# DLRM tower, one core: ten tables on chip instead of nine, with five and nine used by the first two units, and the layers of the last unit but one behind the last products

## The chip, the cores and the metric

One Trainium2 chip, one of its cores. The metric is the time of one execution on the device in microseconds. The engines are TensorE (PE in the profile, its weight loads PEld), VectorE (DVE), ScalarE (ACT), GpSimd (POOL) and SyncE (SP). They run side by side, each in the order of its own instruction list, and meet at semaphores.

## The reference, cut to what matters

For each of 2048 samples 26 ids select one row of 128 floats from each of 26 tables. Together with the dense features (field 0) these are 27 fields; all their pairwise dot products go through three dense layers.

```python
e  = stack([tbl_t[ids[:, t]] for t in range(26)], axis=1)          # (2048, 26, 128)
sd = einsum('bfd,bd->bf', e, dense);  ss = einsum('bfd,bgd->bfg', e, e)
z  = concatenate([dense, sd, ss[:, iu, ju]], axis=1)               # iu, ju: pairs f < g
h  = relu(concatenate([z, dense], axis=1) @ W_top1 + b_top1)       # 607 -> 512
h  = relu(h @ W_top2 + b_top2)                                     # 512 -> 256
y  = h @ W_top3                                                    # 256 -> 1
```

Twelve of the tables have 1000 rows, the others 1250, 12500 or 125000.

## The kernel before, in words

**Tiles and units.** The samples are 16 tiles of 128; two tiles are a unit of 256. For every tile the kernel needs `eT`, the fields with the 128 features on the partitions. It gets a field in one of two ways.

**Gathered tables (17).** POOL issues one indirect DMA for each table and tile (L342), which brings 128 rows into one place of the ring `rows` (40 places). TensorE transposes them in lots of up to four (`transpose_lot`, L528) into `turned`, and ACT copies the lot to `eT` (L442). Seventeen rows are four lots of four and one of one. Row number r of the whole run (17 per tile) waits until the lot of row r-40 was turned.

**Selected tables (9).** A table of 1000 rows lies on chip as 125 partitions x 8 cells, split into `table_hi` and `table_lo` (ACT, L429, and DVE, L369, from a raw copy that lies in buffers not yet in use). SP loads the unit's 256 ids for that table to all partitions (`ids_spread`, L237, ring of 4). DVE compares them with the row numbers of one cell (L363): one instruction makes the 0/1 matrix of one cell, four of them are a part, and the ring `onehot` holds three parts. TensorE does two matmuls for each cell (`select`, L515 and L517), 16 for a table and unit, and ACT copies the sum to `eT` (L452).

**Products and layers.** `multiply` (L545) makes the products of a quarter of a tile in 32 small matmuls; ACT or DVE copies them to `gram`. SP stores a tile's `gram` to DRAM (`store`, L263) and reads it back in the layout of the layers (`bring_back`, L272). `layer` is one of seven pieces of the dense layers of a job: four of the first (L562, L568), two of the second (L574), one of the third (L580). Jobs 0 to 6 are units 0 to 6; the last unit is two jobs, one for each tile.

**Order of the work.** All orders are written out by hand. First comes a start, in which unit 0 is selected and tile 0 transposed. Then come stages s = 1 to 16 of eight slots m each. In stage s TensorE multiplies tile s-1 (slots 0, 2, 4, 6), transposes the lots of tile s (`LOT_AT`), and selects a share of unit (s+1)//2 by `cells_before`: a unit is spread over an odd stage and the following even one, in 15 windows, so that 72 cells are 4.8 in a slot. `PIECE_AT` puts the seven pieces of a job into the slots; those of unit 6 stand in slots 5 to 7 of stage 15. The queue of SP has, for stage s, the loads of `ids_spread`, then `store(s-1)` and `bring_back(s-1)`; in an odd stage the loads are those of tables 3 to 7 of the unit, in an even one that of table 8 and those of tables 0 to 2 of the next unit. Each waits until DVE is through with the ids four loads before. DVE makes parts so that they are up to three ahead of what TensorE uses (`parts_by`). Before stage 1 DVE also waits for all weights (`w_in`, L404) and adds the two halves that meet the dense features (L405).

Of the kernel before, what the change touches and what calls it, by code (L numbers as in the profile page):

```python
# [12 lines left out]
P = 128  # L13
# [19 lines left out]
SELECTED = [7, 12, 13, 18, 20, 22, 23, 24, 25]  # L33
GATHERED = [t for t in range(TABLES) if t not in SELECTED]
NS, NG = len(SELECTED), len(GATHERED)
# [3 lines left out]

FIELD_OF = {t: 1 + n for n, t in enumerate(GATHERED + SELECTED)}  # L40
FIRST_SELECTED = 1 + NG

LOTS = [list(range(n, min(n + 4, NG))) for n in range(0, NG, 4)]
NL = len(LOTS)

SLOTS = 8
LOT_AT = {0: 0, 2: 1, 3: 2, 5: 3, 6: 4}
PART = 4
PARTS = NS * CELLS // PART
UNIT_CELLS = NS * CELLS  # L50
WINDOW = 2 * SLOTS - 1

ROWS_RING = 40
# [12 lines left out]
def cells_before(w):  # L66

    return min(UNIT_CELLS, UNIT_CELLS * w // WINDOW)


def parts_by(w):

    return min(PARTS, cells_before(w) // PART + PARTS_RING)

# [5 lines left out]

PIECE_AT = {}
# [3 lines left out]
for _p, _m in enumerate([5, 5, 6, 6, 7, 7, 7]):  # L85
    PIECE_AT.setdefault((TILES - 1, _m), []).append((UNITS - 2, _p))
# [31 lines left out]
def pair_order():  # L118

    field = [0] + [1 + t for t in GATHERED + SELECTED]  # L120
# [14 lines left out]
def dlrm_tower(nc, xT_in, ids_rows, ids_cols, tables, W_top1, b_top1, W_top2, b_top2, W_top3, out):  # L135
    N1, N2 = W_top1.shape[1], W_top2.shape[1]
    assert N1 == L1 * P and N2 == L2 * P and W_top1.shape[0] == 2 * P + PAIRS
    assert all(tables[t].shape[0] == SELECTED_ROWS == CP * CELLS for t in SELECTED)
# [3 lines left out]
    with ExitStack() as ctx:  # L142
# [6 lines left out]
        def sem(name):  # L149
# [27 lines left out]
        RAWS = 6  # L177
        raws = [eT[:, 2:4, :, :, :].rearrange("p t q i f -> p (t q i f)")[:, k * CELLS * P:(k + 1) * CELLS * P]
                for k in range(RAWS)]
# [51 lines left out]
        def _(sp):  # L231
            def load_spread(i):

                u, k = divmod(i, NS)
                if i >= IDS_RING:
                    sp.wait_ge(parts_made, 2 * (i - IDS_RING) + 2)
                sp.dma_start(ids_spread[:, i % IDS_RING, :],  # L237
                             ids_rows[k:k + 1, u * UNIT:(u + 1) * UNIT].partition_broadcast(P))\
                  .then_inc(spread_in[i % IDS_RING], 16)

            def load_table(k):
                if k >= RAWS:
                    sp.wait_ge(table_hi_ready, k - RAWS + 1)
                    sp.wait_ge(table_lo_ready, k - RAWS + 1)
                raw = raws[k % RAWS]
                flat = tables[SELECTED[k]].rearrange("(p c) d -> p (c d)", p=CP)
                sp.dma_start(raw[0:112, :], flat[0:112, :]).then_inc(raw_in[k], 16)
                sp.dma_start(raw[112:CP, :], flat[112:CP, :]).then_inc(raw_in[k], 16)
# [29 lines left out]
            load_spread(0)  # L278
            load_table(0)
            load_spread(1)  # L280
            load_table(1)
            load_spread(2)
            load_spread(3)
            load_table(2)
            load_x(0)
            for k in range(3, NS):
                load_table(k)
                load_spread(k + 1)
            load_x(1)
            load_spread(NS + 1)  # L290
            load_spread(NS + 2)
# [14 lines left out]
            for s in range(1, TILES + 1):  # L306
                if s % 2 == 1 and X_RING <= (s + 3) // 2 < UNITS:
                    load_x((s + 3) // 2)
                u = (s + 1) // 2
                if s % 2 == 1 and u < UNITS:  # L310
                    for k in range(3, NS - 1):
                        load_spread(NS * u + k)
                elif s % 2 == 0 and u < UNITS:
                    load_spread(NS * u + NS - 1)
                    if u + 1 < UNITS:
                        for k in range(3):
                            load_spread(NS * (u + 1) + k)
                store(s - 1)
                bring_back(s - 1)
# [5 lines left out]
        @block.gpsimd  # L325
        def _(pool):
            nc.gpsimd.iota(row_int[:, :], pattern=[[1, CELLS]], base=0, channel_multiplier=CELLS)\
              .then_inc(row_int_ready, 1)
            nc.gpsimd.memset(ident[:, :], 0.0).then_inc(ident_clear, 1)
            pool.wait_ge(ident_clear, 1)  # L330
            nc.gpsimd.affine_select(out=ident[:, :], in_=ident[:, :], compare_op=ALU.not_equal, fill=1.0,
                                    base=0, pattern=[[-1, P]], channel_multiplier=1).then_inc(ident_ready, 1)
            pool.wait_ge(ids_in, 16)
            for T in range(TILES):
                for n, lot in enumerate(LOTS):
                    for j in lot:
                        at = T * NG + j
                        if at >= ROWS_RING:

                            old = at - ROWS_RING  # L340
                            pool.wait_ge(lots_turned, NL * (old // NG) + (old % NG) // 4 + 1)
                        nc.gpsimd.indirect_dma_start(  # L342
                            out=rows[:, at % ROWS_RING, :], out_offset=None, in_=tables[GATHERED[j]],
                            in_offset=bass.IndirectOffsetOnAxis(
                                ap=ids[:, T, GATHERED[j]:GATHERED[j] + 1], axis=0),
                        ).then_inc(landed[T % 3][n], 16)

        @block.vector
        def _(dve):
# [4 lines left out]
            def make_part(u, h):  # L354

                i, at = NS * u + h // 2, PARTS * u + h
                if h % 2 == 0:
                    dve.wait_ge(spread_in[i % IDS_RING], 16 * (i // IDS_RING + 1))
                if at >= PARTS_RING:
                    dve.wait_ge(parts_used, at - PARTS_RING + 1)  # L360
                for j in range(PART):
                    c = PART * (h % 2) + j
# [35 lines left out]
            for k in range(NS):  # L398
                lower_part(k)
                make_part(0, 2 * k)  # L400
                make_part(0, 2 * k + 1)
            for h in range(PARTS_RING):
                make_part(1, h)
# [4 lines left out]
            for s in range(1, TILES + 1):  # L408
                for m in range(SLOTS):
# [3 lines left out]
                    if u < UNITS and 0 < w < WINDOW:  # L413
                        for h in range(parts_by(w - 1), parts_by(w)):
                            make_part(u, h)
# [10 lines left out]
        def _(act):  # L426
# [10 lines left out]
            def copy_lot(T, n):  # L437
                L, f0, k = NL * T + n, 1 + LOTS[n][0], len(LOTS[n])
# [7 lines left out]
            def copy_chosen(u, k):  # L446

                i, t = NS * u + k, 2 * u % ET_RING
                if k == 0:
                    free(2 * u + 1)  # L450
                act.wait_ge(parts_used, (CELLS // PART) * (i + 1))
                nc.scalar.copy(eT[:, t:t + 2, :, :, FIRST_SELECTED + k].rearrange("p t q i -> p t i q"),  # L452
# [25 lines left out]
            for k in range(NS):  # L478
                if k + 2 < NS:
                    upper_part(k + 2)  # L480
                copy_chosen(0, k)
                if k in EARLY_LOTS:
                    copy_lot(0, EARLY_LOTS[k])
            copy_dense(0)

            for s in range(1, TILES + 1):
                for m in range(SLOTS):
                    if m % 2 == 0 and copier(s - 1, m // 2) == 1:
                        copy_products(s - 1, m // 2)
                    if s < TILES and m in LOT_AT:  # L490
                        copy_lot(s, LOT_AT[m])
                    u, w = window_of(s, m)
                    if u < UNITS and w < WINDOW:
                        for k in range(cells_before(w) // CELLS, cells_before(w + 1) // CELLS):
                            copy_chosen(u, k)
# [4 lines left out]
        def _(pe):  # L500
            def select(u, cells):

                for q in cells:
                    k, c = divmod(q, CELLS)
                    i, at = NS * u + k, PARTS * u + q // PART
                    if c == 0:
                        if u == 0:
# [14 lines left out]
            def transpose_lot(T, n):  # L522
                L, lot = NL * T + n, LOTS[n]
                pe.wait_ge(landed[T % 3][n], 16 * len(lot) * (T // 3 + 1))
                if L >= 2:
                    pe.wait_ge(lots_out, L - 1)
                for k, j in enumerate(lot):
                    last = nc.tensor.transpose(turned[L % 2][:, k, :], rows[:, (T * NG + j) % ROWS_RING, :], ident[:, :])  # L528
                last.then_inc(lots_turned, 1)

            def multiply(T, m):

                at = T * BATCHES + m
                if m == 0:
                    pe.wait_ge(lots_out, NL * (T + 1))
                    pe.wait_ge(chosen_out, NS * (T // 2 + 1))
# [52 lines left out]
            for k in range(NS):  # L589
                select(0, range(k * CELLS, (k + 1) * CELLS))  # L590
                if k in EARLY_LOTS:
                    transpose_lot(0, EARLY_LOTS[k])

            for s in range(1, TILES + 1):
                for m in range(SLOTS):
                    if m % 2 == 0:
                        multiply(s - 1, m // 2)
                    if s < TILES and m in LOT_AT:
                        transpose_lot(s, LOT_AT[m])
                    u, w = window_of(s, m)  # L600
                    if u < UNITS and w < WINDOW:
                        select(u, range(cells_before(w), cells_before(w + 1)))
# [10 lines left out]
EARLY_LOTS = {1: 0, 3: 1, 4: 2, 6: 3, 7: 4}  # L613
# [23 lines left out]
```

## Time and profile before

| | us |
|---|---|
| three timed runs | 391.15, 391.60, 392.38 (median 391.6) |
| profiled execution | 390.98, of which span 389.1 |
| busy in the span | PE 347.7, PEld 316.6, DVE 218.1, ACT 153.3, POOL 259.3 |

The span runs from the first to the last instruction of the profiled execution. Busy time leaves out issue, branch and semaphore instructions; POOL's gaps between two indirect DMAs are such time. The profile names a granted TensorE clock for a stretch as a share of 2.4 GHz.

### The profile page before, as it was taken

How to read it: one execution, taken by the hardware profiler on the slowest of the kernel's cores; microseconds unless marked ns; L12 is line 12 of the kernel's file. 1: busy time of each engine (PE TensorE's matmuls, PEld its weight loads, DVE VectorE, ACT ScalarE, POOL GpSimd, SP SyncE). 2: the span in 40 equal slices, each digit the busy share in tenths (PEclk: the TensorE clock that was granted, in tenths of full speed). 3: DMA queues.
4: the chain of work that ended last, by engine and by line, in shares of the span. 5: the costliest groups of instructions: out<-in, count | busy, mean ns of one | idle time of the engine just before them, and what ended most of it. 6: DMA issues, size and time to landing. Idle time of an engine off the chain costs nothing.

```text
span 389.1 us, 9743 instructions
## 1 busy us (share of the span) xinstructions
PE 347.7 (89%) x3976; PEld 316.6 (81%) x3976; DVE 218.1 (56%) x656; ACT 153.3 (39%) x228; POOL 259.3 (67%) x279
## 2 busy tenths in 40 slices
PE   2676759989899999999999999999999999979856
PEld 1675649978799889988998999888998999957856
DVE  1999846663754756555574586285656557312311
ACT  2255425555245453435344534454334533320100
POOL 5777777777777777777777777777777777730000
PEclk9989988999999999999999999999999999989988
DMA  7999873553653565545654464346554763412110
GB/s 180 226 222 225 188 174 90 110 127 94 135 113 84 114 120 119 112 90 110 139 119 86 111 143 116 73 105 128 114 113 91 97 134 86 86 52 39 37 38 1
DMA packets 75921, 44.17 MB, mean 114 GB/s; under 512 B 53298, under 2 KB 69794, under 8 KB 75878
## 3 DMA queue, kind: packets, MB, share of 16 engines
q1 hardware_dynamic: 67174, 25.72, 33.8%
q0 software_dynamic: 8704, 17.84, 18.3%
q8 instruction: 31, 0.51, 0.5%
q14 instruction: 12, 0.10, 0.1%
HBM read 37.78 MB, written 5.76 MB: 112 GB/s over the span
## 4 chain that ended last, share of the span: by engine, by line
PE 67%; DMA 13%; DVE 9%; SPq 7%; issue 3%; ACT 1%; DVEq 0%; ACTq 0%
PE chosen_ps L515 15%; PE chosen_ps L517 13%; PE product L545 12%; PE layer_ps L568 10%; DVE onehot L363 7%; PE layer_ps L574 6%; PE turned L528 6%; DMA gram_dram<-gram 3%; DMA ids_spread<-in_ids_rows 3%; PE layer_ps L562 3%; DMA b<-in_b_top 3%; DMA eT<-in_tbl 3%; SPq L263 2%; SPq L272 2%; PE layer_ps L580 1%
## 5 line engine op out<-in xcount | busy, mean ns | idle before, releaser
L342 POOL DMA_INDIRECT rows<-in_tbl,ids x272 | 258.5, 950 | 84.5 <-issue 75.3
L363 DVE TENSOR_SCALAR onehot<-ids_spread,row_of 128x256 fp32r<-128x256 int32 x576 | 180.1, 383 | 41.0 <-DMA ids_spread<-in_ids_rows 29.6
L515 PE MATMUL chosen_ps<-onehot,table_hi 125*128 125x256 f32 x576 | 157.5, 307 | 25.1 <-DVE onehot L363 24.8
L517 PE MATMUL chosen_ps<-onehot,table_lo 125*128 125x256 f32 x576 | 145.6, 286 | 0.0
L515 PEld LDWEIGHTS chosen_ps<-onehot,table_hi 125*128 125x128 f32 x576 | 112.8, 196 | 31.5 <-issue 16.1
L517 PEld LDWEIGHTS chosen_ps<-onehot,table_lo 125*128 125x128 f32 x576 | 112.5, 195 | 0.3
L471 ACT COPY gram<-product 118x416 f32<-118x416 f32 x58 | 53.4, 921 | 85.3 <-PE product L545 82.3
L442 ACT COPY eT<-turned 128x512 f32<-128x512 f32 (+1 forms) x80 | 52.4, 655 | 62.3 <-PE turned L528 62.3
L545 PE MATMUL product<-eT 128*54 128x52 f32 x2048 | 64.9, 217 | 2.3 <-ACT eT L460 1.3
L545 PEld LDWEIGHTS product<-eT 128*54 128x54 f32 x2048 | 57.0, 131 | 11.9 <-issue 4.2
L452 ACT COPY eT<-chosen_ps 128x256 f32<-128x256 f32 x72 | 46.0, 639 | 42.0 <-PE chosen_ps L517 41.9
L568 PE MATMUL layer_ps<-pairs,w1p 117*128 117x256 f32 (+1 forms) x216 | 51.2, 377 | 4.5 <-DMA pairs<-gram_dram 4.5
L568 PEld LDWEIGHTS layer_ps<-pairs,w1p 117*128 117x128 f32 x216 | 40.7, 208 | 10.4 <-DMA pairs<-gram_dram 3.6
L528 PE MATMUL turned<-ident,rows 128*128 128x128 f32 x272 | 46.5, 287 | 2.4 <-DMA rows<-in_tbl,ids 2.4
L389 DVE TENSOR_SCALAR h1T<-layer_ps,b 128x256 f32<-128x256 f32 (+1 forms) x36 | 16.3, 452 | 54.5 <-PE layer_ps L568 54.5
L528 PEld LDWEIGHTS turned<-ident,rows 128*128 128x128 f32 x272 | 31.8, 143 | 7.2 <-DMA rows<-in_tbl,ids 2.8
L392 DVE TENSOR_SCALAR h2T<-layer_ps,b 128x256 f32<-128x256 f32 (+1 forms) x18 | 8.2, 454 | 46.6 <-PE layer_ps L574 46.6
L574 PE MATMUL layer_ps<-h1T,w 128*128 128x256 f32 (+1 forms) x144 | 30.4, 357 | 1.7 <-DVE h1T L389 1.7
L574 PEld LDWEIGHTS layer_ps<-h1T,w 128*128 128x128 f32 x144 | 24.0, 190 | 4.7 <-DVE h1T L389 2.4
L562 PE MATMUL layer_ps<-xT,w1d 128*128 128x256 f32 (+1 forms) x72 | 21.2, 378 | 0.0
L429 ACT CAST table_hi<-eT 125x1024 fp32r<-125x1024 f32 x9 | 9.4, 1048 | 22.2 <-DMA eT<-in_tbl 22.2
L369 DVE TENSOR_TENSOR table_lo<-eT,table_hi 125x1024 fp32r<-125x1024 f32 x9 | 11.2, 1244 | 8.6 <-ACT table_hi L429 8.6
(18 smaller groups left out, 47.2 us busy)
## 6 DMA issues: line engine op xcount, KB each, us to landing
ids_spread<-in_ids_rows SPq DMA_DIRECT2D x72, 128.0 KB
gram_dram<-gram SPq DMA_DIRECT2D x64, 87.8 KB
rows<-in_tbl,ids POOLq DMA_INDIRECT x272
eT<-in_tbl SPq DMA_DIRECT2D x9, 448.0 KB
pairs<-gram_dram SPq DMA_DIRECT2D x32, 58.5 KB
xT<-in_xT SPq DMA_DIRECT2D x8, 128.0 KB, 4.4
pairs<-gram_dram SPq DMA_DIRECT2D x16, 45.5 KB
w1p<-in_W_top SPq DMA_DIRECT2D x1, 702.0 KB
```

The lines of the kernel that those rows point to most:

```text
L342: nc.gpsimd.indirect_dma_start(out=rows[:, at % ROWS_RING, :], out_offset=None, in_=tables[GATHERED[j]], in_offset=bass.IndirectOffsetOnAx ...
L363: made = nc.vector.tensor_scalar(onehot[:, at % PARTS_RING, j, :], ids_spread[:, i % IDS_RING, :], row_of[:, c:c + 1], None, ALU.is_equal)
L442: nc.scalar.copy(eT[:, T % ET_RING, :, :, f0:f0 + k].rearrange("p q i f -> p i q f"), turned[L % 2][:, 0:k, :].rearrange("p f (i q) -> p i ...
L452: nc.scalar.copy(eT[:, t:t + 2, :, :, FIRST_SELECTED + k].rearrange("p t q i -> p t i q"), chosen_ps[i % 2][:, 0:UNIT].rearrange("p (t i q ...
L471: nc.scalar.copy(gram[0:USED, T % 2, :, :, m * BATCH:(m + 1) * BATCH].rearrange("p i g k -> p k (i g)"), product[m % 2][0:USED, 0:BATCH * ...
L515: nc.tensor.matmul(chosen_ps[i % 2][:, 0:UNIT], table_hi[0:CP, k, c, :], hot, start=(c == 0), stop=False)
L517: last = nc.tensor.matmul(chosen_ps[i % 2][:, 0:UNIT], table_lo[0:CP, k, c, :], hot, start=False, stop=(c == CELLS - 1))
L528: last = nc.tensor.transpose(turned[L % 2][:, k, :], rows[:, (T * NG + j) % ROWS_RING, :], ident[:, :])
L545: last = nc.tensor.matmul(product[m % 2][half * HALF:half * HALF + PAIR * FIELDS, k * PAIR * COLS:(k + 1) * PAIR * COLS], eT[:, T % ET_RIN ...
L562: nc.tensor.matmul(bank[:, 0:n], w1d[:, p * P:(p + 1) * P], xT[:, u % X_RING, first:first + n], start=True, stop=False)
L568: last = nc.tensor.matmul(bank[:, 0:n], w1p[0:PC, c, p * P:(p + 1) * P], pairs[0:PC, u % 2, c, first:first + n], start=False, stop=(c == C ...
L574: last = nc.tensor.matmul(bank[:, 0:n], w2[:, c, (p - L1) * P:(p - L1 + 1) * P], h1T[:, c, first:first + n], start=(c == 0), stop=(c == L1 ...
```

## The change

- `CHOICE` lists ten tables that are kept on chip, table 6 being the new one. `PER_UNIT` says how many of them a unit selects: unit 0 the first five, unit 1 nine, units 2 to 7 ten. The others are gathered: 21 for each tile of unit 0, 17 for unit 1, 16 for the rest. The fields stand in `eT` in one fixed order.
- Lots follow from that: six for tiles 0 and 1, five for tiles 2 and 3, four for the rest, in the slots that `LOT_AT` gives.
- `HEAD`: the first 16 cells (two tables) of unit 1 are selected in the start; the remaining 56 are spread over stages 1 and 2.
- The ring `rows` has 28 places for 40. The raw tables lie in `gram`, `pairs` and `h1T` (five places for six), and the loads of the weights, two of which go to `h1T`, wait for the tenth `table_lo`.
- The order of SP's loads in the start changes, and each unit's loads of ids follow its number of tables.
- The seven pieces of unit 6 stand behind the last product (stage 16, slot 7) instead of in stage 15.

```diff
-SELECTED = [7, 12, 13, 18, 20, 22, 23, 24, 25]
+CHOICE = [25, 24, 23, 22, 20, 18, 13, 12, 7, 6]
+PER_UNIT = [5, 9] + [10] * 6
-LOT_AT = {0: 0, 2: 1, 3: 2, 5: 3, 6: 4}
+LOT_AT = {4: [0, 2, 4, 6], 5: [0, 2, 3, 5, 6], 6: [0, 1, 3, 4, 6, 7]}
+HEAD = {1: 2 * CELLS}
-ROWS_RING = 40
+ROWS_RING = 28
-def cells_before(w):
-    return min(UNIT_CELLS, UNIT_CELLS * w // WINDOW)
+def cells_before(u, w):
+    head = HEAD.get(u, 0)
+    return min(PER_UNIT[u] * CELLS, head + (PER_UNIT[u] * CELLS - head) * w // WINDOW)
-for _p, _m in enumerate([5, 5, 6, 6, 7, 7, 7]):
-    PIECE_AT.setdefault((TILES - 1, _m), []).append((UNITS - 2, _p))
+for _p in range(PIECES):
+    PIECE_AT.setdefault((TILES, SLOTS - 1), []).append((UNITS - 2, _p))
...
+            load_table(8)
+            load_spread(1, 2)
+            load_table(9)
             load_x(1)
-            load_spread(NS + 1)
-            load_spread(NS + 2)
+            load_spread(1, 3)
+            sp.wait_ge(table_lo_ready, NS)
             sp.dma_start(w1x[:, 0, :], W_top1[0:P, :]).then_inc(w_in, 16)
...
                 if s % 2 == 1 and u < UNITS:
-                    for k in range(3, NS - 1):
-                        load_spread(NS * u + k)
+                    for k in range(4 if u == 1 else 3, min(PER_UNIT[u], 8)):
+                        load_spread(u, k)
                 elif s % 2 == 0 and u < UNITS:
-                    load_spread(NS * u + NS - 1)
+                    for k in range(8, PER_UNIT[u]):
+                        load_spread(u, k)
                     if u + 1 < UNITS:
                         for k in range(3):
-                            load_spread(NS * (u + 1) + k)
+                            load_spread(u + 1, k)
                 store(s - 1)
                 bring_back(s - 1)
...
+            for k in range(HEAD[1] // CELLS):
+                select(1, range(k * CELLS, (k + 1) * CELLS))
+                transpose_lot(0, 4 + k)
```

## Rows read from the trace of the kernel before

**Rows 1.** The page, part 1: busy time, share of the span, instructions.

```profile
PE 347.7 (89%) x3976; PEld 316.6 (81%) x3976; DVE 218.1 (56%) x656; ACT 153.3 (39%) x228; POOL 259.3 (67%) x279
```

**Rows 2.** Windows: stretch, length, then busy us of each engine, granted clock, DMA share, GB/s.

```profile
84.53:106.34 21.81, 19.26 (x238) 17.50 (x238) 10.96 (x36) 9.26 (x14) 16.33 (x19) 1.00 0.50 114
127.64:148.06 20.42, 20.14 (x247) 18.48 (x246) 14.16 (x47) 9.24 (x14) 15.54 (x17) 1.00 0.64 123
337.11:361.77 24.66, 20.66 (x210) 16.85 (x209) 5.29 (x10) 4.63 (x7) 5.66 (x6) 0.93 0.29 56
377.00:381.00 4.00, 4.00 (x19) 4.00 (x20) 0.70 (x2) 0.00 (x0) 0.00 (x0) 0.50 0.00 0
```

**Rows 3.** Timeline of POOL (start, length, instruction, idle before) and TensorE's last awaited lot.

```profile
3.44 1.10 POOL L342 DMA_INDIRECT rows<-in_tbl,ids  x1 [1.88 <-DMA ids<-in_ids_cols]
...
91.18 0.94 POOL L342 DMA_INDIRECT rows<-in_tbl,ids  x1 [0.30 <-issue]
...
342.34 0.94 POOL L342 DMA_INDIRECT rows<-in_tbl,ids  x1 [0.30 <-PE turned L528]
...
345.05 0.79 PE L528 MATMUL turned<-ident,rows 128*128 128x128 f32 x4 [1.83 <-DMA rows<-in_tbl,ids]
```

**Rows 4.** Timeline of TensorE in stage 7, from its first product on.

```profile
169.36 1.01 PE L545 MATMUL product<-eT 128*54 128x52 f32 x32
...
173.49 0.28 PE L515 MATMUL chosen_ps<-onehot,table_hi 125*128 125x256 f32 x1
...
173.73 0.28 PE L515 MATMUL chosen_ps<-onehot,table_hi 125*128 125x256 f32 x1
...
181.13 0.60 PE L562 MATMUL layer_ps<-xT,w1d 128*128 128x256 f32 x2
...
182.86 0.60 PE L528 MATMUL turned<-ident,rows 128*128 128x128 f32 x4
```

**Rows 5.** Timelines of SP and DVE in the same stage, and stage 6's last product.

```profile
165.24 1.01 PE L545 MATMUL product<-eT 128*54 128x52 f32 x32
...
177.96 2.30 SPq L237 DMA_DIRECT2D ids_spread<-in_ids_rows  x2
...
182.17 1.28 DVE L363 TENSOR_SCALAR onehot<-ids_spread,row_of 128x256 fp32r<-128x256 int32 x4 [4.13 <-DMA ids_spread<-in_ids_rows]
```

**Rows 6.** Timelines of ACT, SP, DVE and TensorE at the end of the start.

```profile
37.45 1.05 ACT L429 CAST table_hi<-eT 125x1024 fp32r<-125x1024 f32 x1 [1.61 <-DMA eT<-in_tbl]
...
39.92 0.43 SPq L292 DMA_DIRECT2D h1T<-in_W_top  x1
...
45.81 1.01 PE L545 MATMUL product<-eT 128*54 128x52 f32 x32 [1.28 <-ACT eT L460]
...
54.38 0.69 DVE L405 TENSOR_TENSOR w1d<-h1T 128x512 f32<-128x512 f32 x1 [7.37 <-DMA b<-in_b_top]
...
56.31 0.58 PE L515 MATMUL chosen_ps<-onehot,table_hi 125*128 125x256 f32 x1 [4.51 <-DVE onehot L363]
```

**Rows 7.** Timeline of TensorE in stage 3, slots 3 and 4.

```profile
90.83 0.60 PE L528 MATMUL turned<-ident,rows 128*128 128x128 f32 x4
...
96.27 1.53 PE L568 MATMUL layer_ps<-pairs,w1p 117*128 117x256 f32 x6 [0.88 <-DMA pairs<-gram_dram]
...
99.91 0.36 PE L515 MATMUL chosen_ps<-onehot,table_hi 125*128 125x256 f32 x1 [1.67 <-DVE onehot L363]
```

**Rows 8.** Timelines of TensorE, SP and DVE at the end.

```profile
365.60 0.49 PE L562 MATMUL layer_ps<-xT,w1d 128*128 128x128 f32 x2
...
366.63 3.27 SPq L263 DMA_DIRECT2D gram_dram<-gram  x4
...
373.14 0.16 DVE L396 COPY y_all<-layer_ps 128x1 f32<-128x1 f32 x1 [0.76 <-PE layer_ps L580]
...
376.80 1.65 PE L568 MATMUL layer_ps<-pairs,w1p 117*128 117x128 f32 x6 [3.37 <-DMA pairs<-gram_dram]
...
387.06 0.16 DVE L396 COPY y_all<-layer_ps 128x1 f32<-128x1 f32 x1 [0.76 <-PE layer_ps L580]
```

More of the change, by code:

```diff
@@ L30 @@
 USED = HALF + PAIR * FIELDS
-SELECTED = [7, 12, 13, 18, 20, 22, 23, 24, 25]
-GATHERED = [t for t in range(TABLES) if t not in SELECTED]
-NS, NG = len(SELECTED), len(GATHERED)
+CHOICE = [25, 24, 23, 22, 20, 18, 13, 12, 7, 6]
+PER_UNIT = [5, 9] + [10] * 6
+NS = len(CHOICE)
 SELECTED_ROWS = 1000
@@ L38, with gathered, lots @@
 CP = SELECTED_ROWS // CELLS
[L40 to L44, printed above, removed]
+TABLE_OF = [None] + [t for t in range(TABLES) if t not in CHOICE] + CHOICE[::-1]
+def gathered(T):
+    return TABLES - PER_UNIT[T // 2]
+def lots(T):
+    return [list(range(f, min(f + 4, gathered(T) + 1))) for f in range(1, gathered(T) + 1, 4)]
+FIRST_ROW = [sum(gathered(t) for t in range(T)) for T in range(TILES + 1)]
+FIRST_LOT = [sum(len(lots(t)) for t in range(T)) for T in range(TILES + 1)]
+LOT_OF_ROW = [FIRST_LOT[T] + n for T in range(TILES) for n, lot in enumerate(lots(T)) for f in lot]
+NL = max(len(lots(T)) for T in range(TILES))
+FIRST_SPREAD = [sum(PER_UNIT[:u]) for u in range(UNITS + 1)]
 SLOTS = 8
-LOT_AT = {0: 0, 2: 1, 3: 2, 5: 3, 6: 4}
+LOT_AT = {4: [0, 2, 4, 6], 5: [0, 2, 3, 5, 6], 6: [0, 1, 3, 4, 6, 7]}
 PART = 4
-PARTS = NS * CELLS // PART
-UNIT_CELLS = NS * CELLS
+TABLE_PARTS = CELLS // PART
 WINDOW = 2 * SLOTS - 1
-ROWS_RING = 40
+HEAD = {1: 2 * CELLS}
+ROWS_RING = 28
 ET_RING = 4
@@ L118, in pair_order @@
 def pair_order():
-    field = [0] + [1 + t for t in GATHERED + SELECTED]
+    field = [0] + [1 + t for t in TABLE_OF[1:]]
     order = []
@@ L137, in dlrm_tower @@
     assert N1 == L1 * P and N2 == L2 * P and W_top1.shape[0] == 2 * P + PAIRS
-    assert all(tables[t].shape[0] == SELECTED_ROWS == CP * CELLS for t in SELECTED)
+    assert all(tables[t].shape[0] == SELECTED_ROWS == CP * CELLS for t in CHOICE)
     out_v = out.rearrange("(p t) o -> p (t o)", p=P)
@@ L173, in dlrm_tower @@
         y_all = sb("y_all", [P, TILES])
-        RAWS = 6
-        raws = [eT[:, 2:4, :, :, :].rearrange("p t q i f -> p (t q i f)")[:, k * CELLS * P:(k + 1) * CELLS * P]
-                for k in range(RAWS)]
+        raws = [flat[:, k * CELLS * P:(k + 1) * CELLS * P] for flat, count in (
+                    (gram[:, :, :, :, :].rearrange("p b i g q -> p (b i g q)"), 3),
+                    (pairs[:, :, :, :].rearrange("p b c s -> p (b c s)"), 1),
+                    (h1T[:, :, :].rearrange("p c s -> p (c s)"), 1)) for k in range(count)]
+        RAWS = len(raws)
         w1x = h1T[:, :, :].rearrange("p c s -> p (c s)").rearrange("p (h n) -> p h n", h=2)
@@ L334, in _ @@
             for T in range(TILES):
[L335 to L337 removed]
+                for n, lot in enumerate(lots(T)):
+                    for f in lot:
+                        at = FIRST_ROW[T] + f - 1
                         if at >= ROWS_RING:
[L340 to L341 removed]
+                            pool.wait_ge(lots_turned, LOT_OF_ROW[at - ROWS_RING] + 1)
                         nc.gpsimd.indirect_dma_start(
[L343 removed]
+                            out=rows[:, at % ROWS_RING, :], out_offset=None, in_=tables[TABLE_OF[f]],
                             in_offset=bass.IndirectOffsetOnAxis(
[L345 removed]
+                                ap=ids[:, T, TABLE_OF[f]:TABLE_OF[f] + 1], axis=0),
                         ).then_inc(landed[T % 3][n], 16)
@@ L396, in layer @@
                     nc.vector.tensor_copy(y_all[:, T:T + n // P], bank[:, 0:n // P]).then_inc(layer_out, 1)
-            for k in range(NS):
+            make_part(0, 0)
+            make_part(0, 1)
+            lower_part(0)
+            for k in range(1, PER_UNIT[0]):
                 lower_part(k)
@@ L401, in _ @@
                 make_part(0, 2 * k + 1)
-            for h in range(PARTS_RING):
-                make_part(1, h)
+            lower_part(5)
+            make_part(1, 0)
+            make_part(1, 1)
+            lower_part(6)
+            make_part(1, 2)
+            make_part(1, 3)
+            lower_part(7)
+            make_part(1, 4)
+            lower_part(8)
+            make_part(1, 5)
+            lower_part(9)
+            make_part(1, 6)
             dve.wait_ge(w_in, 16 * WEIGHTS)
@@ L413, in _ @@
                     if u < UNITS and 0 < w < WINDOW:
-                        for h in range(parts_by(w - 1), parts_by(w)):
+                        for h in range(parts_by(u, w - 1), parts_by(u, w)):
                             make_part(u, h)
@@ L477, in _ @@
             upper_part(1)
-            for k in range(NS):
-                if k + 2 < NS:
-                    upper_part(k + 2)
+            for k in range(PER_UNIT[0]):
+                upper_part(k + 2)
                 copy_chosen(0, k)
@@ L483, in _ @@
                     copy_lot(0, EARLY_LOTS[k])
+            for k in range(HEAD[1] // CELLS):
+                upper_part(PER_UNIT[0] + 2 + k)
+                copy_chosen(1, k)
+                copy_lot(0, 4 + k)
+            for k in range(PER_UNIT[0] + 2 + HEAD[1] // CELLS, NS):
+                upper_part(k)
             copy_dense(0)
@@ L522, in transpose_lot @@
             def transpose_lot(T, n):
-                L, lot = NL * T + n, LOTS[n]
-                pe.wait_ge(landed[T % 3][n], 16 * len(lot) * (T // 3 + 1))
+                L, lot = FIRST_LOT[T] + n, lots(T)[n]
+                pe.wait_ge(landed[T % 3][n], 16 * sum(len(lots(t)[n]) for t in range(T % 3, T + 1, 3) if n < len(lots(t))))
                 if L >= 2:
                     pe.wait_ge(lots_out, L - 1)
-                for k, j in enumerate(lot):
-                    last = nc.tensor.transpose(turned[L % 2][:, k, :], rows[:, (T * NG + j) % ROWS_RING, :], ident[:, :])
+                for k, f in enumerate(lot):
+                    last = nc.tensor.transpose(turned[L % 2][:, k, :], rows[:, (FIRST_ROW[T] + f - 1) % ROWS_RING, :],
+                                               ident[:, :])
                 last.then_inc(lots_turned, 1)
@@ L588, in _ @@
                     nc.tensor.transpose(bank[:, k * P:(k + 1) * P], ident[:, :], ident[:, :])
-            for k in range(NS):
+            for k in range(PER_UNIT[0]):
                 select(0, range(k * CELLS, (k + 1) * CELLS))
@@ L592, in _ @@
                     transpose_lot(0, EARLY_LOTS[k])
+            for k in range(HEAD[1] // CELLS):
+                select(1, range(k * CELLS, (k + 1) * CELLS))
+                transpose_lot(0, 4 + k)
             for s in range(1, TILES + 1):
```

72 lines of the change are left out of this document (40 added, 32 removed).

## The prediction, made before the changed kernel ran

> **What bounds the kernel now.** I read the page's busy times first, then windows cut at the stages, then the waits, last the timelines of POOL, TensorE and SP. TensorE is busy 347.7 of 389.1 us [rows 1], and by stages it is full: 20.14 of 20.42 us in stage 5, at full clock [rows 2]. So the middle is bound by TensorE's own work. It is slack in three places: before 56 us, in stages 1 to 3, and from stage 15 on (20.66 of 24.66 us, then waits for the round trip of `gram` through DRAM).
>
> The second thing to see is POOL. It issues row 0 at 3.44, row 70 at 91.18 and row 270 at 342.34 [rows 3]: (342.34 - 3.44) / 270 = 1.255 us each, with the same step all the way, so it is never held up. 17 rows are 21.3 us for a tile, against stages of 20.4 to 21.8 us [rows 2]: gathers are as long as the stages, and at the end they decide. Row 270 was issued at 342.34 and TensorE went on with its lot at 345.05, 2.7 us later, after a wait of 1.83 us.
>
> The third is SP's order. In an odd stage the ids of table 3 are loaded only after `bring_back` of the tile before. In stage 7 the load is issued at 177.96, DVE starts at 182.17 (DMA about 4.2 us) and has the part at 183.45 [rows 5]. The stage began at 169.36, and TensorE, after the lot at 182.86 (0.4 us), reaches that part's first cell (cell 24) at about 183.25 [rows 4]: the slack is nothing.
>
> **The change, part by part.** Times are those of the profiled execution; it took 390.98 us for a span of 389.1 (1.9 more), 0.6 below the median of the runs, 391.6.
>
> *Prices.* A cell is 173.73 - 173.49 = 0.24 us of TensorE, eight cells 1.9 us [rows 4]. A transposed row costs about 0.1 us (lot of four 0.4). POOL saves 1.255 us for each row not gathered. In all there are 592 cells for 576 and 268 rows for 272, so TensorE's whole work grows by only 16 x 0.24 - 0.4 = 3.4 us. What counts is where the work stands.
>
> *Start.* Ten tables must land instead of nine, but with five loads of ids for unit 0 instead of nine. The bytes that SP moves up to the last table are 9 x 0.51 + 10 x 0.13 + 0.34 = 6.3 MB before, 10 x 0.51 + 8 x 0.13 + 0.34 = 6.5 MB after, so the last table, converted at 37.45 before [rows 6], comes 1 to 3 us later, and stage 1 can begin when it is converted and the dense features are copied: about 40.5 us, 5 earlier than the 45.8 of before [rows 6]. That gain meets the weights: their loads began at 39.92 and DVE had them at 54.38 [rows 6], 14.5 us. Now they wait for the tenth `table_lo`, about 41.4, so they come at about 56; behind that wait stand all further parts, so TensorE goes on at about 57.5, where it went on at 56.3 [rows 6]. It then stands at cell 28 of unit 1 instead of cell 12 (the head and four slots), but has 524 cells ahead instead of 492: 32 x 0.24 = +7.6 us. Bounds for the weights: 53 us (less competition) and 59 us.
>
> *Rows for tiles 2 and 3.* The first four tiles take 21 + 21 + 17 + 17 = 76 gathers for 68. In stage 3, slot 3, TensorE needs row 70 (the 12th of tile 3); before, that slot needed row 62. Row 70 is issued at 91.18 whatever TensorE does [rows 3] and lands 2.7 to 4.2 us later: I take 94.5. TensorE passed that lot at 90.83 before [rows 7]; by the resume above it would be there at about 91.5, so it waits some 3 us, and this date absorbs whatever the start gives or takes up to these 3 us. From that lot to stage 4 it was 106.34 - 90.83 = 15.5 us with 2.55 us of waits (0.88 for pairs and 1.67 for a part [rows 7]), which are now hidden by the wait for the row. So stage 4 begins at 94.5 + 12.95 + two cells 0.5 = 108, before 106.34: +1.7.
>
> *Stages 4 to 14, ten tables.* Unit 2 has 4 cells more from here and units 3 to 7 eight each: 44 x 0.238 = +10.5 us. The eleven lots of one row fall away: 11 x 0.09 = -1.0. With 5.33 cells a slot instead of 4.8, cell 24 comes in slot 4 ahead of that slot's layer piece (181.13 to 182.86, 1.73 us) and ahead of the lot of slot 5 (0.4): 2.1 us sooner, 11.75 us after the stage begins. The load of ids hangs on the last product of the stage before: 165.24 to 183.45 is 18.2 us, in stages 5 to 13 between 17.5 and 19.0, mean 18.1. From that product to the next stage it was 169.36 - 165.24 = 4.1 us; a lot of four instead of one and one more cell make it 4.7. So the part is there 13.4 us after the stage begins, and TensorE waits 1.6 us in each odd stage, where it waited 0.2 on the mean: five stages x 1.4 = +7.0. Bounds: 0 (the load comes as soon as the quickest one, below) and 2.2 us a stage. Stage 15 begins at 337.11 + 1.7 + 10.5 - 1.0 + 7.0 = 355.3 [rows 2].
>
> The loads for the even stages (tables 8 and 9) go 6 us into the stage, 1 us before they are needed, so I cost them at nothing; if they are late, below 1 us a stage. The shorter ring costs nothing: row r waits for row r-28, 35 us of gathers earlier, and TensorE falls behind POOL by only 2.5 us a tile.
>
> *End.* Stages 15 and 16 now hold only products, lots and one layer piece. Eight products of 0.94 us with lots and copies come to 11.0 us, against 28.5 from 337.11 to the last product before [rows 2, 8]. Then job 6: four pieces of 1.73 us, 3.5 us for the second layer, 0.95 for the third and two waits for DVE of 0.85: 13.1. Job 7 from 365.60 to its copy at 373.14 is 7.5 us, 7.4 to the next job's first instruction. Job 8 took from 376.80 to 387.06, 10.3 us, with the clock granted at 0.50 between 377 and 381 [rows 2, 8]; it comes right behind job 7 with no pause, so I take 7.5 at full clock. Then 2.1 us to the end of the span. Sum from stage 15: 11.0 + 13.1 + 7.4 + 7.5 + 2.0 = 41.0 us, before 389.1 - 337.11 = 52.0: -11.0. The last tile's round trip (366.63 to 376.80, 10.2 us) is hidden: `store(15)` has to wait on SP until `bring_back(14)` is issued, 16.7 us after stage 15 begins, and its pairs are there at 27, before job 8 needs them at 31.5. After the change the rows of tile 15 are long there.
>
> *Sum.* 389.1 + 1.7 + 10.5 - 1.0 + 7.0 - 11.0 = 396.3; + 1.9 = 398.2 for the execution, + 0.6 = 398.8 against the median. The tail and the start can each be some 2 us off.
>
> One rule on the disputed load. The Trainium skill, DMA: Bandwidth & Descriptors, Anatomy of one DMA, fits a transfer as about 2.0 us plus its bytes over 436 GB/s (for the GpSimd path), an estimate of 2.3 us for 131 KB. By it the wait in the odd stages would be gone and the result near 391; the traced 4.2 us, with other transfers beside it, speak against that.
>
> **The rivals.**
>
> A: *the loads of ids come early enough.* If the DMA takes 2.5 us instead of 4.2 and SP is freed a little sooner, there being fewer gathers beside it, the odd stages wait as before: 398.8 - 7.0 = 391.8, no change. For it: the load behind `bring_back` in stage 2 was there in 3 us. Against: in all five odd stages from 5 to 13 it took 4.1 us or more, and four loads are issued at once.
>
> B, on the other side: *gathers, not TensorE, set the pace.* The place is stages 4 to 15. If TensorE's fullness is in truth waiting that the profile shows as busy, 16 rows a tile make a stage 20.1 us. The last lot (row 267) is then there at 345.05 - 3 x 1.255 = 341.3 and is turned 5.9 us into stage 15; the end is 41.0 - 5.9 later, 376.4, or 379 as a median. It decides if a stage of unit 3 is under 21 us. Against it: stages full at full clock, and waits for rows only twice, at the end.
>
> C: *the start is worse.* If the weights come after 59 us, the 3 us of cover in stage 3 are used up, and further waits for parts follow in stages 1 and 2, since fewer cells stand between `bring_back` and the next part: 3 to 6 us more, 402 to 405.
>
> D: *the end doesn't shrink*: job 6 behind the last product only takes the place of the waits, and the clock stays low at the end. Then 5 to 6 us more, 404. Against: TensorE has no pause there, and it got full clock for job 7 before.
>
> **How the numbers follow.** Forecast 0.67 (394.5 to 402), A 0.13, B 0.05, C 0.09, D 0.06. The predicted time is the forecast's, 398.7. The measurement tells about 0.3% (1.2 us) from no change. Faster by more than that: B, a third of A and a little more for a start that gives more than I see, 0.11; within it: a third of A and the forecast's fringe, 0.08; slower 0.81. The range is 391.5 to 403.5; the likeliest case alone is 394.5 to 402.
>
> **What would show it.** Stage 1's first product near 40.5, DVE's `w1d` near 56, the lot of stage 3's slot 3 near 94.5 with a wait for `rows`; stages 4, 6, 8 near 22 us, stages 5, 7, 9 near 23 with a wait for the one-hot part of 1 to 2 us at cell 24; stage 15 near 355; no wait for pairs and full clock after the last product. I am wrong if even stages stay at 21.3 us, if stage 15 begins before 350, or if the span from stage 15 to the end is over 44 us.

## The result, and the profile after

The changed kernel took 408.6 us (median of four runs, 406.36 to 410.91), against 391.6: ratio 1.043 with an interval of 1.035 to 1.052. Forecast was 398.7, in a range of 391.5 to 403.5. The side was right, the size was not: 17 us slower where 7 were forecast. The profiled execution took 410.91 us with a span of 409.1, the longest of the four. Against the medians the forecast is 9.9 us short, against this execution 12.8 us (409.1 of span for 396.3); the stages below can only be read from this one. Executions of one kernel lie up to 2% apart; the medians below take in all of them, the ratios only those within 1.5% of the kernel's fastest.

The first part of the page of the changed kernel answers to [rows 1]:

```profile
PE 353.4 (86%) x4004; PEld 321.5 (79%) x4004; DVE 222.6 (54%) x673; ACT 151.2 (37%) x221; POOL 257.3 (63%) x275
```

TensorE has 5.7 us more work, where 3.4 were worked out; the rest may be the lower clock behind the waits, which was not measured by itself. The span has 20 us more, so most of the loss is waiting. By windows, TensorE's idle time from stage 1 to stage 4 is 20.0 us against 8.4 before, from stage 4 to stage 15 it is 10.9 against 2.7, and from stage 15 to the end 6.5 against 11.8. The stages, by their first product (us; the forecast named a date for some of them only):

| | stage 1 | 2 | 3 | 4 | 5 | 7 | 9 | 11 | 13 | 15 | end |
|---|---|---|---|---|---|---|---|---|---|---|---|
| before | 45.8 | 68.5 | 84.5 | 106.3 | 127.6 | 169.4 | 211.3 | 252.8 | 295.5 | 337.1 | 389.1 |
| forecast | 40.5 | | | 108 | | | | | | 355.3 | 396.3 |
| after | 40.9 | 63.0 | 87.3 | 115.0 | 138.0 | 183.6 | 229.3 | 274.7 | 322.6 | 367.6 | 409.1 |

The excess of 12.8 us over the forecast is 7 us by stage 4, 5.3 from there to stage 15 and 0.5 at the end. Windows of stages 2 and 3, of 3.7 us after a wait in stage 11, and of the end (columns as in [rows 2]):

```profile
63.00:87.33 24.33, 14.42 (x201) 13.18 (x200) 9.48 (x32) 8.92 (x13) 18.46 (x20) 0.86 0.40 97
87.33:114.95 27.62, 23.30 (x245) 20.75 (x245) 12.30 (x39) 9.69 (x15) 20.92 (x23) 0.88 0.49 102
288.45:292.16 3.71, 3.71 (x13) 3.12 (x14) 1.10 (x4) 0.00 (x0) 2.63 (x3) 0.64 0.61 121
367.56:409.10 41.54, 34.99 (x441) 31.36 (x440) 11.75 (x27) 5.90 (x8) 0.00 (x0) 1.00 0.21 38
```

Stage 2 has 14.4 us of work in 24.3. The waits of TensorE in those two stages of over 1.2 us, bar one of 1.23 at 69.42, and the last product of stage 2 (84.34), from its timeline:

```profile
78.26 1.11 PE L581 MATMUL turned<-ident,rows 128*128 128x128 f32 x4 [7.24 <-DMA rows<-in_tbl,ids]
...
84.34 1.01 PE L599 MATMUL product<-eT 128*54 128x52 f32 x32
...
95.64 0.66 PE L581 MATMUL turned<-ident,rows 128*128 128x128 f32 x4 [1.24 <-DMA rows<-in_tbl,ids]
...
102.36 0.55 PE L568 MATMUL chosen_ps<-onehot,table_hi 125*128 125x256 f32 x1 [3.01 <-DVE onehot L397]
```

The 7.24 us are for the third lot of tile 2, whose last row is row 53. POOL issued it at 71.81, so it took 6.4 us to be there, where the forecast had 2.7 to 4.2 for row 70:

```profile
71.81 0.94 POOL L376 DMA_INDIRECT rows<-in_tbl,ids  x1 [0.30 <-issue]
```

The lot at 95.64 has row 70, forecast for 94.5. The wait at 102.36, for a part, is one of the two that the forecast had called hidden. SP and DVE around it:

```profile
86.35 3.60 SPq L289 DMA_DIRECT2D gram_dram<-gram  x4
94.17 1.94 SPq L298 DMA_DIRECT2D pairs<-gram_dram  x3
96.93 6.88 SPq L263 DMA_DIRECT2D ids_spread<-in_ids_rows  x5
...
100.85 2.61 DVE L397 TENSOR_SCALAR onehot<-ids_spread,row_of 128x256 fp32r<-128x256 int32 x8 [6.12 <-DMA ids_spread<-in_ids_rows]
```

### The profile page after: what moved, and what is told of

It is laid out like the page before. It is cut to its first block, busy times and chain, and to the rows that moved or that the text cites. A ratio compares the mean times of both kernels' runs of the same rounds, so it can differ in the third digit from the quotient of the medians.

```text
span 409.1 us, 9806 instructions
## 1 busy us (share of the span) xinstructions
PE 353.4 (86%) x4004; PEld 321.5 (79%) x4004; DVE 222.6 (54%) x673; ACT 151.2 (37%) x221; POOL 257.3 (63%) x275
## 4 chain that ended last, share of the span: by engine, by line
PE 56%; DMA 16%; DVE 9%; SPq 7%; issue 7%; POOL 2%; ACT 2%; DVEq 0%; ACTq 0%
PE layer_ps L622 11%; PE chosen_ps L568 11%; PE chosen_ps L570 10%; PE product L599 9%; DVE onehot L397 7%; DMA ids_spread<-in_ids_rows 6%; PE layer_ps L628 6%; PE turned L581 5%; DMA gram_dram<-gram 4%; PE layer_ps L616 4%; SPq L298 3%; SPq L289 2%; DMA rows<-in_tbl,ids 2%; POOL rows L376 2%; DMA b<-in_b_top 2%
## 5 line engine op out<-in xcount | busy, mean ns | idle before, releaser
L397 DVE TENSOR_SCALAR onehot<-ids_spread,row_of 128x256 fp32r<-128x256 int32 x592 | 182.7, 379 | 49.5 <-DMA ids_spread<-in_ids_rows 29.3
L568 PE MATMUL chosen_ps<-onehot,table_hi 125*128 125x256 f32 x592 | 165.3, 312 | 22.4 <-DVE onehot L397 16.4
L570 PE MATMUL chosen_ps<-onehot,table_lo 125*128 125x256 f32 x592 | 150.7, 288 | 0.0
L568 PEld LDWEIGHTS chosen_ps<-onehot,table_hi 125*128 125x128 f32 x592 | 116.5, 197 | 28.8 <-issue 16.8
L570 PEld LDWEIGHTS chosen_ps<-onehot,table_lo 125*128 125x128 f32 x592 | 116.7, 197 | 0.8
L489 ACT COPY eT<-turned 128x512 f32<-128x512 f32 (+1 forms) x70 | 49.3, 705 | 40.2 <-PE turned L581 40.2
L581 PEld LDWEIGHTS turned<-ident,rows 128*128 128x128 f32 x268 | 29.6, 146 | 27.8 <-DMA rows<-in_tbl,ids 24.6
L616 PEld LDWEIGHTS layer_ps<-xT,w1d 128*128 128x128 f32 x72 | 11.6, 196 | 0.2
L476 ACT CAST table_hi<-gram 125x1024 fp32r<-125x1024 f32 x6 | 6.3, 1048 | 9.8 <-DMA gram<-in_tbl 9.8
```

Source lines behind the costliest of these rows:

```text
L489: nc.scalar.copy(eT[:, T % ET_RING, :, :, f0:f0 + k].rearrange("p q i f -> p i q f"), turned[L % 2][:, 0:k, :].rearrange("p f (i q) -> p i ...
L568: nc.tensor.matmul(chosen_ps[i % 2][:, 0:UNIT], table_hi[0:CP, k, c, :], hot, start=(c == 0), stop=False)
L570: last = nc.tensor.matmul(chosen_ps[i % 2][:, 0:UNIT], table_lo[0:CP, k, c, :], hot, start=False, stop=(c == CELLS - 1))
L616: nc.tensor.matmul(bank[:, 0:n], w1d[:, p * P:(p + 1) * P], xT[:, u % X_RING, first:first + n], start=True, stop=False)
```

## The experiments

All ratios are against the kernel before, run beside them on the same chip. The changed kernel was measured once, with 1.043 (1.035 to 1.052) against its own runs of before, and not again beside the experiments. The intervals of runs 4, 6, 8 and 9 overlap with that one, so what an edit did is read first from the stages in its trace.

**1. Only the layers moved, in the kernel before.**

```diff
-for _p, _m in enumerate([5, 5, 6, 6, 7, 7, 7]):
-    PIECE_AT.setdefault((TILES - 1, _m), []).append((UNITS - 2, _p))
+for _p in range(PIECES):
+    PIECE_AT.setdefault((TILES, SLOTS - 1), []).append((UNITS - 2, _p))
```

> The kernel before with one edit: the seven layer pieces of unit 6 stand behind the last product. Theory (the end gains by itself, the tables cost): rows 268 to 271 still decide when stage 15 can go on, so the last product ends near 352 instead of 365.6, then 13.1 + 7.4 + 7.5 us of layers at full clock and 2 us to the end: span near 382, 7 us faster, ratio 0.98. Rival (the end does not shrink, the layers only fill the waits): span 388 to 389, no change.

386.43 us, ratio 0.990 (0.987 to 0.994): faster, by half of what was expected. Its timeline of TensorE near the end:

```profile
345.40 1.11 PE L528 MATMUL turned<-ident,rows 128*128 128x128 f32 x4 [2.85 <-DMA rows<-in_tbl,ids]
346.45 1.74 PE L545 MATMUL product<-eT 128*54 128x52 f32 x32
```

The layers start at 354.0, two us later than reckoned: after the wait for the last rows the next product takes 1.74 us instead of 1.01. The rows decide there; from the first layer to the end the clock is 1.00.

**2. The layers put back, in the changed kernel.** The same edit the other way round.

> The changed kernel with the layer pieces of unit 6 put back into stage 15. Theory: the end from stage 15 on grows from 41.5 us to 47 to 50 (no wait for rows as there was before, but the round trip of the last tile is open again and the clock falls): 6 to 8 us slower than the changed kernel, 413 to 418 us. Rival (the layers behind the last product are part of the loss): 400 to 405.

417.49 us, ratio 1.068 (1.061 to 1.076), 9 to 10 us slower than the changed kernel. The rival falls: the move gains, and more where the rows no longer decide.

**3. Eight gathers fewer.**

```diff
+def brought(T):
+    return gathered(T) - (SKIPPED if T < 2 else 0)        # SKIPPED = 4
...
                     for f in lot:
+                        if f > brought(T):
+                            continue
```

> The changed kernel without the last four gathers of tile 0 and of tile 1: those fields are transposed from four rows that are there already, so eight gathers are left out and every later row is issued 10 us earlier. All other work is the same. Theory (late rows in stages 1 to 3 cost): the waits for rows of stages 2 and 3 (68 to 96 us) go, stage 4 begins near 105 to 107 instead of 115, 8 to 10 us faster than the changed kernel, about 399. Rival (the loads of ids behind bring_back set these stages anyway): at most 2 to 3 us faster.

This kernel leaves out the last four gathers of tiles 0 and 1 and transposes rows that are there already in their place, so its output is not the reference's. 404.35 us (399.82 to 407.72), ratio 1.028 (1.022 to 1.034): 4 us faster than the changed kernel by the medians, 6 by the ratios, less than the 8 to 10 of the theory. Its windows of stages 2 and 3:

```profile
64.10:82.10 18.00, 14.44 (x200) 13.33 (x200) 9.17 (x32) 8.43 (x13) 13.43 (x16) 0.91 0.52 111
82.10:107.80 25.70, 21.63 (x245) 19.79 (x245) 12.04 (x39) 9.56 (x15) 19.60 (x21) 0.93 0.52 107
```

The same work as in the changed kernel in stage 2 (14.4 us) in 18.0 us instead of 24.3; stage 4 begins at 107.8 instead of 115.0. Stage 3 is little shorter: with no wait for rows left, TensorE waits 4.07 us at 96.60 for a part. In it the ids decide, as the next run shows.

**4. Five places for ids, table 3 ahead of `bring_back`.**

```diff
-ROWS_RING = 28
+ROWS_RING = 26
-IDS_RING = 4
+IDS_RING = 5
-                    for k in range(4 if u == 1 else 3, min(PER_UNIT[u], 8)):
+                    for k in range(4, min(PER_UNIT[u], 9)):
...
-                    for k in range(8, PER_UNIT[u]):
+                    for k in range(9, PER_UNIT[u]):
                         load_spread(u, k)
                     if u + 1 < UNITS:
-                        for k in range(3):
+                        for k in range(4):
```

> The changed kernel with five places for ids instead of four (and 26 places for rows instead of 28), so that table 3's ids are loaded ahead of store and bring_back and not behind them. Theory (the load behind bring_back costs an odd stage about 1 us and stage 3 three): the waits at cell 24 go in stages 3 to 13, 6 to 8 us faster than the changed kernel, about 401. Rival (TensorE's work and not the wait makes the stages longer, or another wait comes in its place): less than 2 us faster; even stages stay at 23 us with their wait of 0.8 us under both.

403.05 us, ratio 1.033 (1.029 to 1.037): 4 us faster than the changed kernel by the ratios, 5.5 by the medians, where 6 to 8 were expected. Its windows of stages 3, 9 and 10:

```profile
90.20:111.30 21.10, 20.17 (x245) 18.48 (x245) 12.11 (x40) 9.73 (x15) 15.92 (x18) 1.00 0.62 110
...
223.50:244.80 21.30, 20.99 (x253) 19.38 (x252) 15.60 (x51) 9.08 (x14) 16.07 (x17) 1.00 0.65 119
244.80:268.00 23.20, 22.40 (x255) 20.42 (x254) 11.69 (x37) 9.11 (x14) 17.54 (x19) 1.00 0.52 103
```

Stage 3 takes 21.1 us instead of 27.6, odd stages 21.1 to 21.3 instead of 21.9 to 24.8, even ones 23.2 as in the changed kernel. Stage 2 stays at 24.7: the rows are not helped.

**5. Nine tables from unit 1 on.** `PER_UNIT = [5] + [9] * 7`.

> The changed kernel with PER_UNIT = [5] + [9] * 7: units 2 to 7 select nine tables and gather 17 rows a tile, as before; the tenth table is still loaded and split in the start but not used. Theory (the tenth table costs a unit 3.8 us of TensorE's time: 1.9 of work, the rest waits for parts, and the gathers it saves give nothing back): stages 5 to 14 take 20.4 and 21.3 us again, the 280 gathers then set the end (last rows near 356), span near 393, 395 in all, 13 us faster than the changed kernel. Rival (the stages are long for another reason, the order of fields or the loads of ids): 404 or more.

396.05 us, ratio 1.014 (1.009 to 1.018), as expected: even stages 21.3 us, odd ones from stage 5 on 20.3 to 22.3, and at the end TensorE waits for the last lot of four of 280 gathers:

```profile
355.85 1.11 PE L581 MATMUL turned<-ident,rows 128*128 128x128 f32 x4 [3.45 <-DMA rows<-in_tbl,ids]
```

**6. Unit 0 with nine tables and the old start.** `PER_UNIT = [9, 9] + [10] * 6`, no head.

> The changed kernel with unit 0 selecting nine tables and no head for unit 1, in the order of start of the kernel before: PER_UNIT = [9, 9] + [10] * 6, 17 rows for each of the first four tiles. Theory (the 21 rows of tiles 0 and 1 cost 8 to 9 us by stage 4 and give nothing lasting): stage 1 begins near 47 instead of 41, stage 4 at 107 to 109 instead of 115; 400 to 402. Rival (the short start is worth its gathers; the late rows come from the bandwidth taken by other transfers): stage 4 at 114 or later, 408 or more.

404.02 us, ratio 1.034 (1.028 to 1.040), some 4 us faster than the changed kernel. Stage 1 begins at 43.5, stage 4 at 109.1, and TensorE waits for rows nowhere. It lies between the two expectations: stage 2 shrinks to 16.5 us, but stage 3 keeps 26.6, now with waits for parts alone (3.61 us at 96.52).

**7. The kernel before, layers last and five places for ids.**

> The kernel before with the layers of unit 6 behind the last product and with five places for ids, table 3's loaded ahead of bring_back. With nine tables TensorE reaches cell 24 just when the part is there, so the fifth place takes away waits of 0.2 to 0.4 us a stage and the occasional one of 1 to 2 us: 384 to 386, 1 to 2 us faster than without it, if gathers (POOL near 345) don't hold the end; if they do, no change against 386.4.

384.64 us, ratio 0.984 (0.980 to 0.988), within the 384 to 386 expected. Run 1, without the fifth place, has 0.990 (0.987 to 0.994); the intervals just touch, so a gain of about 0.6% is likely and no more.

**8. Parts made one whole part earlier.**

```diff
-    return min(PER_UNIT[u] * TABLE_PARTS, cells_before(u, w) // PART + PARTS_RING)
+    return min(PER_UNIT[u] * TABLE_PARTS, (cells_before(u, w) + PART - 1) // PART + PARTS_RING)
```

> The changed kernel with DVE making parts by the next whole part instead of the last (cells_before rounded up), so that the part for a slot's last cells is made ahead of the layer's ReLU of the slot before. Theory: the wait of 0.7 to 0.8 us in each even stage goes, 4 to 5 us faster than the changed kernel; odd stages still wait for the ids. Rival: DVE then comes late with the ReLU or waits for its ring, and nothing is won.

402.88 us, ratio 1.029 (1.023 to 1.036), 5 to 6 us faster than the changed kernel. Its windows of stages 9 and 10, the wait gone from the even stage:

```profile
224.40:247.60 23.20, 21.20 (x255) 19.44 (x254) 15.94 (x50) 9.02 (x14) 17.47 (x19) 1.00 0.61 115
247.60:269.70 22.10, 22.10 (x253) 20.34 (x252) 11.55 (x38) 9.07 (x14) 16.86 (x18) 1.00 0.46 105
```

The odd stages still wait for ids, in stages 5, 7, 9 and 11 longer than in the changed kernel (1.11, 1.85, 1.61 and 2.33 us against 0.83, 1.14, 0.85 and 1.86), so part of the gain is lost again there, for a reason that no run shows.

**9. The weights for `w1d` on their own semaphore.** DVE waits for two of the seven weight loads instead of all.

> The changed kernel with the two halves for w1d on a semaphore of their own: DVE goes on when these two have landed (they are the first issued, near 47) and waits for the other weights only ahead of the first ReLU. DVE's stop of 8.9 us goes. Theory (in stages 1 to 3 the rows decide, lot 2 of tile 1 is turned at 52 anyway, and row 70 has its date): 1 to 3 us faster than the changed kernel. Rival (the weights hold the start): 6 us or more faster.

406.26 us, ratio 1.039 (1.031 to 1.047): 2 us by the medians, within the spread of the two kernels' runs. DVE's stop falls from 8.9 to 2.1 us, but after one part DVE stops again, for ids:

```profile
52.82 2.33 DVE L398 TENSOR_SCALAR onehot<-ids_spread,row_of 128x256 fp32r<-128x256 int32 x8 [5.72 <-DMA ids_spread<-in_ids_rows]
```

Their loads stand behind the weights in SP's list (47.21), and in the changed kernel DVE goes on with its parts at 52.78. Stage 2 begins at 64.3 (63.0 in the changed kernel), stage 4 at 111.5 (115.0). So the wait for the weights alone held nothing; what a start is worth in which ids and weights are both earlier, this run doesn't show.

**10. Both repairs of the waits for parts (4 and 8).**

> The changed kernel with both repairs of the waits for parts: five places for ids, and parts made one whole part earlier. Theory (two separate waits, 1.0 to 1.2 us in an odd stage and 1.0 in an even one, beside 1.9 us of plain work for the tenth table): odd stages 21.3, even stages 22.1, their sum 43.4 = 41.7 + 1.9 - 0.2; about 9 us faster than the changed kernel, 399, still 2% slower than the kernel before. Rival (one wait only moves into the other): 403, as each alone.

398.14 us, ratio 1.022 (1.015 to 1.028). Windows of stages 9 and 10, of its shortest execution (393.51; the other four took 397.9 to 399.9):

```profile
219.82:241.12 21.30, 21.00 (x255) 19.43 (x256) 15.84 (x51) 9.15 (x14) 16.12 (x18) 1.00 0.63 121
241.12:263.22 22.10, 22.10 (x255) 20.34 (x255) 11.37 (x37) 9.03 (x14) 16.92 (x18) 1.00 0.48 105
```

Together 43.4 us, the number that was expected. The two waits have separate causes, and neither edit takes away the other's. From stage 4 to stage 15 the traces have 252.6 us in the changed kernel, 245.2 with the fifth place, 249.2 with earlier parts and 239.4 with both.

**11 and 12. What helped, put together.** Layers last, unit 0 with nine tables, 4, 8 and 9; in 11 the last four units have ten tables, in 12 none.

> A version that takes what helped: layers of unit 6 behind the last product, unit 0 with nine tables, five places for ids, parts made earlier, the two halves of w1d on their own semaphore, and PER_UNIT = [9] * 4 + [10] * 4. By stage 4 TensorE is near 98, units 4 to 7 add 4 x 1.7 us, stage 15 begins near 336, and the 264 gathers end near 335: span 377 to 379, ratio 0.97. Rival (rows or waits for parts hold it where they held the others): 384, no better than the kernel before with two of these edits.

> The same with PER_UNIT = [9] * 8, so 272 gathers. Theory: TensorE is ready for stage 15 near 328, but row 270 lands near 345, so the end is where it was with gathers deciding, span 382 to 383; the ten tables of the last four units are then worth 4 to 5 us although each costs TensorE 1.7 us. Rival (gathers have slack): faster than e11 by 5 us or more.

11 took 382.71 us, ratio 0.980 (0.973 to 0.986); 12 took 384.36, ratio 0.984 (0.978 to 0.990). Both beat the kernel before and the changed one. Both went against part of what was expected: stages 1 and 2 shrink to 15.3 us each (DVE's stop for the weights is gone), then stage 3 grows to 25.1 and 29.3, so part of the gain is given back to the rows (waits of 2.71 us for them in both, and in 12 one of 4.48 at 96.8), and 11 reaches stage 15 at 339.6 instead of 336, with a span of 381.2 instead of 377 to 379. In 12 stage 15 begins at 340.4, not near 328, so it did not make the comparison that it was meant for. That ten tables in the last units are worth 4 to 5 us is not confirmed: 1.7 us lie between the medians, and the intervals overlap.

## Why the prediction was wrong in size

**Start.** Stage 1 at 40.5: it was 40.9. The weights at 56: they were there at 52.05, 10.2 us after the first was issued instead of 14.5. This sizing error did not matter: in run 9 DVE has its two weight loads at 45.2, and only one of its parts comes sooner.

**Rows for tiles 2 and 3, the step that failed.** Its date held within 1.1 us, in part by luck: row 70 was forecast for 94.5 and turned at 95.64. The 91.18 that it was worked out from is row 69 in the trace before; row 70 is at 92.42 there, and at 93.15 after the change, from where it landed in 2.5 us. What failed are two things beside it. First, the forecast looked for late rows at row 70 alone, with the term "lands 2.7 to 4.2 us later" from the end of the run, where little else moves. Row 53 needed 6.4 us, and row 32, during the weights, 6.3 (issued at 45.61, turned at 51.91 after a wait of 4.98). So stage 2 took 24.3 us, where it had taken 16.0 before. Second, the sentence that the 2.55 us of waits of stage 3 "are now hidden by the wait for the row". Only a wait that ends before TensorE, coming from the row, gets there is hidden. TensorE reached the part's cell 3.7 us after the lot of row 70 (99.35), which by the forecast's date is 98.2. The ids of table 3 hang on the last product of stage 2, so by the forecast's own 18.1 us this had to come by 80.1; before it came at 81.32. So the wait would have shown even with row 70 at its date and stage 2 ending as before: the forecast moved cell 24 ahead of slot 4's layer piece for stages 5 to 13, but not for stage 3, which selects from unit 2 too. As stage 2 was late, the product came at 84.34, and 84.34 + 18.1 = 102.4 is when TensorE went on (102.36). Behind that wait the first layer piece (eight matmul records, 1.73 us [rows 4]) took 3.5 us at half clock:

```profile
102.40:108.00 5.60, 5.60 (x18) 4.47 (x19) 2.06 (x7) 0.02 (x1) 4.20 (x5) 0.50 0.67 140
```

3.0 us of wait and about 2.8 of clock (an estimate, half of these 5.6 us), with 1.1 for the row, make the 7 us by stage 4. Runs 3 and 4 take away the one and the other cause: stage 4 begins 7.2 and 3.6 us earlier.

**Ten tables, stages 4 to 14.** Forecast were 1.7 us of work and 1.4 us of wait for a unit; measured are (367.6 - 138.0) / 5 = 45.9 us against 41.9, +4.0. The work is right: with both waits gone two stages take 43.4 us (run 10), 41.7 + 1.9 - 0.2. The wait at cell 24 is there, at the place named: 0.83, 1.14, 0.85, 1.86 and 0.61 us in the changed kernel, forecast 1.6; the fifth place for ids takes 0.8 to 1.2 us from an odd stage and 3.5 from stage 11. What was left out is the even stage, where the forecast looked for late ids alone and put them at nothing. It makes the 5.3 us: even stages took 23.1 us where the forecast had about 22, odd ones 22.8 on the mean where it had about 23. There a wait of 0.67 to 0.82 us stands near the end of slot 1:

```profile
212.65 0.39 PE L568 MATMUL chosen_ps<-onehot,table_hi 125*128 125x256 f32 x1 [0.82 <-DVE onehot L397]
```

With 5.33 cells a slot the part for cell 52 is made in slot 1 behind the ReLU of slot 0's layer piece; run 8 makes it ahead of that and takes 1.0 to 1.1 us from each even stage. In some stages a wait brings the clock down as well: in stage 11 a wait of 1.86 us is followed by 3.7 us with 0.64 granted, and the stage takes 24.8 us. Such stages stand at other places in other executions (stage 7 in run 2, stage 9 in run 3, 25 us each). That they make the difference between executions of the changed kernel (406.4 to 410.9 us) fits their size but was not tried.

**The shorter ring.** "Costs nothing" held for TensorE, for another reason than the one given: POOL does wait for it from row 212 on (eight times, some 10 us in total), only TensorE was far behind by then and waited for no rows.

**End.** 41.0 us forecast, 41.5 measured, at full clock and with no wait for pairs. D falls, and so does B: even stages became longer with 16 gathers a tile, and shorter with 17 (run 5). A falls too. C named a worse start with 3 to 6 us and further waits for parts; it was 7 us, and C's condition (weights after 59 us) did not come. None of the forecast's three signs of being wrong came either: all of them looked for a kernel faster than forecast or a longer end, none for a slower middle.

## What to carry to other kernels

A wait is hidden by another only if it ends before the engine, coming from the other one, gets there, and where both hang on the same late stage it moves with it: follow each wait to the instruction that its chain starts from before calling it covered. When a schedule packs more work into a slot, check every producer that has a fixed lead (here three parts of four cells), in each kind of stage, and not only the one that was already tight. A latency read where the DMA engines have little to do is no upper bound elsewhere. Work moved behind the last product filled a round trip and kept the clock up; that edit alone was worth 1% in the kernel before, and it stood in the same change as others that cost 6 to 7% (run 2).

## What the runs showed of the hardware

Gathers of 128 rows for which TensorE waited landed 2.5 to 2.9 us after the issue of the last of the lot at many places, but 5.3 to 7.6 us after it between 45 and 54 us and between 72 and 85 us in five of the changed kernels' traces; in both stretches SP had just issued loads of 0.5 to 1.8 MB. While the tables load, 13 to 36 us, they took 7.2 to 8.0 us in the changed kernel, and later ones can be slow too: row 236 took 7.4 us in run 1 and row 143 took 8.2 us in run 5, each beside loads of ids. That SP's loads are the cause was not tried by itself.

After several waits of 1.9 to 3 us TensorE was at half clock: 0.50 granted from 102.4 to 108.0 us after the wait of 3.01, and in run 1 a product of 1.74 us instead of 1.01 after the wait of 2.85. It was not so after every such wait: after one of 2.01 us in run 1 (307.28) the granted clock stayed at 1.00.
